# A convolution, attention and expert kernel: routing by half images instead of whole ones

## The edit

Every routing is done for 16 tiles (half an image) at a time, in buffers half as wide, so there are eight routings of 28 chained steps instead of four of 30. The first half of image b is routed in the drain of its own second half: its logits are read and its experts picked between the last statistics, its rank products follow the image's last logits, and it is published then. The second half is routed in the key batches of the next image, from reading the logits to publishing, so that nothing is left behind the diagonal weights. A publication is followed by 32 sends. For the last image, 32 sends follow the routing of its first half; of the other 32, five come ahead of the results and 27 in nine rounds, three a round.

```diff
@@ -42,6 +42,7 @@
 X_IN = 16 * PT
 PER_STAGE = 32
 SGRP = 4
+NTH = NT // 2
 PAIRS = TILES // 2
 ROUNDS = PAIRS // XRING
 
@@ -161,17 +162,17 @@
         assert t0 <= ring0
 
...
@@ -283,9 +284,10 @@
 
             return 3 if mixed(1, b) else 0
 
-        def rank_banks(b):
-
-            return (7, 7) if mixed(1, b + 1) else (1, 0)
+        def rank_places(r):
+
+            first = 1 if r >= 2 * B - 3 else 7
+            return (ps[:, first, 0:NTH * E], ps[:, 7, 0:NTH * E]), first == 7
 
         def kind_rows(j):
 
@@ -618,11 +620,13 @@
                 nc.gpsimd.indirect_dma_start(rows_dram[:, :], bass.IndirectOffsetOnAxis(ap=slot[:, b % 2, k, t:t + 1], axis=0),
                                              tokrows[:, b % 2, t], None).then_inc(sm(f"scattered{b % 2}{t // per}"), 16)
 
-            for b in range(B - 1):
-                pause(pool, sm("routed"), b + 1)
-                for k in range(TOP):
-                    for t in range(NT):
-                        send(b, k, t)
+            def places(h):
+                return [(k, t) for k in range(TOP) for t in range(h * NTH, (h + 1) * NTH)]
+
+            for r in range(2 * B - 1):
+                pause(pool, sm("routed"), r + 1)
+                for k, t in places(r % 2):
+                    send(r // 2, k, t)
 
 
             def store_results(rnd, u):
@@ -634,21 +638,21 @@
                         .then_inc(sm(f"y_stored{u}"), 16)
 
 
-            pause(pool, sm("routed"), B)
-            sends = iter([(k, t) for k in range(TOP) for t in range(NT)])
+            pause(pool, sm("routed"), 2 * B)
+            sends = iter(places(1))
 
             def send_next():
                 k, t = next(sends)
                 send(B - 1, k, t)
 
-            SEND_ROUNDS = 8
-            AT_ONCE = TOP * NT - SEND_ROUNDS * (XRING - 1)
+            SEND_ROUNDS = 9
+            AT_ONCE = TOP * NTH - SEND_ROUNDS * 3
             assert 0 <= AT_ONCE and SEND_ROUNDS < EARLY_ROUNDS - 1
             for _ in range(AT_ONCE):
                 send_next()
             for rnd in range(SEND_ROUNDS):
                 for u in range(XRING):
-                    if u:
+                    if u in (2, 4, 6):
                         send_next()
                     store_results(rnd, u)
             with pool.Fori(SEND_ROUNDS, ROUNDS) as rnd:
@@ -888,14 +892,21 @@
 
             first_half_pe(0, 1, nothing)
 
-            def ranks(b):
-
-                first, second = rank_banks(b)
-                pe.wait_ge(sm("picked"), b + 1)
-                nc.tensor.matmul(ps[:, first, :], mean_w[:], hb[:, :, :], start=True, stop=True).then_inc(sm("ranks_done"), 1)
-                if first == second:
-                    pe.wait_ge(sm("ranks_read"), b + 1)
-                nc.tensor.matmul(ps[:, second, :], lower[:], hb[:, :, :], start=True, stop=True).then_inc(sm("ranks_done"), 1)
+            def counts_of(r):
+
+                pe.wait_ge(sm("picked"), r + 1)
+                nc.tensor.matmul(rank_places(r)[0][0], mean_w[:], hb[:, :, :], start=True, stop=True).then_inc(sm("ranks_done"), 1)
+
+            def ranks_of(r):
+
+                if rank_places(r)[1]:
+                    pe.wait_ge(sm("ranks_read"), r + 1)
+                nc.tensor.matmul(rank_places(r)[0][1], lower[:], hb[:, :, :], start=True, stop=True).then_inc(sm("ranks_done"), 1)
+
+            def ranks(r):
+
+                counts_of(r)
+                ranks_of(r)
 
             def second_half_pe(b, earlier, convolve):
                 pe.wait_ge(sm("agg_kv_in"), b * 64 + 64)
@@ -922,6 +933,8 @@
 
                 def logits(n):
                     pe.wait_ge(sm("tnt_ready"), b * NB + n + 1)
+                    if n == NB // 2:
+                        pe.wait_ge(sm("logits_read"), 2 * b + 1)
                     for q in range(4):
                         t = 4 * n + q
                         last = nc.tensor.matmul(ps[:, 7, t * E:(t + 1) * E], tnt[:, q], gw[:], start=True, stop=True)
@@ -937,12 +950,15 @@
                         if 0 <= m < NB:
                             work(m)
 
-                attention_pe(pe, 1, b, convolve, None if earlier is None else lambda: ranks(earlier), along=(along_first, along_then))
+                attention_pe(pe, 1, b, convolve, None if earlier is None else lambda: ranks(2 * earlier + 1), along=(along_first, along_then))
                 for n in range(NB, NB + DEPTH):
                     along_first(n)
                     convolve(0, 2)
                     along_then(n)
+                    if n == NB + DEPTH - 1:
+                        counts_of(2 * b)
                     convolve(0, 2)
+                ranks_of(2 * b)
 
             first_half_pe(1, 2, convolve)
             first_half_pe(2, 3, convolve)
...
@@ -1150,9 +1166,9 @@
 
             first_half_act(0, 1, nothing)
 
-            def gates(b):
-
-                act.wait_ge(sm("gap_ready"), b + 1)
+            def gates(r):
+
+                act.wait_ge(sm("gap_ready"), r + 1)
                 nc.scalar.activation(gate[:, 1], gap[:, 0], ACT.Exp).then_inc(sm("exp_ready"), 1)
 
             def second_half_act(b, earlier, evacuate):
@@ -1189,12 +1205,13 @@
                         if 0 <= m < NB:
                             work(m)
 
-                attention_act(act, 1, b, evacuate, None if earlier is None else lambda: gates(earlier), along=(along_first, along_then))
+                attention_act(act, 1, b, evacuate, None if earlier is None else lambda: gates(2 * earlier + 1), along=(along_first, along_then))
                 for n in range(NB, NB + DEPTH):
                     if mixed(1, b):
                         along_first(n)
                     along_then(n)
                     evacuate(1)
+                gates(2 * b)
 
             first_half_act(1, 2, evacuate)
             first_half_act(2, 3, evacuate)
@@ -1233,7 +1250,7 @@
                 experts(PAIRS - 2 + u, u)
 
 
-        def attention_dve(dve, half, b, evacuate, between=None, ahead=None, along=None, later=None):
+        def attention_dve(dve, half, b, evacuate, between=None, ahead=None, along=None, own=None):
             nk = batches(half)
 
             for n in range(nk if half == 0 else 0):
@@ -1251,10 +1268,19 @@
             if half:
                 if between:
                     between[0]()
-                evacuate(nk // 2 + 1)
+                    between[1]()
+                evacuate(1)
                 if between:
-                    between[1]()
-                evacuate(nk - nk // 2 - 1)
+                    between[2]()
+                evacuate(nk // 2)
+                if between:
+                    for part in between[3:6]:
+                        part()
+                evacuate(1)
+                if between:
+                    for part in between[6:]:
+                        part()
+                evacuate(nk - nk // 2 - 2)
 
             dve.wait_ge(sm(f"kv_done{half}"), b * nk + nk)
             nc.vector.tensor_tensor(bd[:, 0:128], ps[:, 6, 0:128], head_mask[:], ALU.mult).then_inc(sm(f"bd_ready{half}"), 1)
@@ -1262,9 +1288,6 @@
                 .then_inc(sm(f"bd_ready{half}"), 1)
             if half:
                 evacuate(3)
-            if later and b == B - 1:
-                for part in later:
-                    part()
 
             def divided(m):
                 dve.wait_ge(sm(f"dn_ready{half}"), b * UNITS + m + 1)
@@ -1285,8 +1308,6 @@
             for n in range(NB):
                 divided(2 * n)
                 divided(2 * n + 1)
-                if later and b < B - 1 and n < len(later):
-                    later[n]()
                 if ahead is not None:
                     if n >= 2:
                         ln_out_dve(dve, ahead, n - 2)
@@ -1308,11 +1329,23 @@
                     along[0](NB - 3)
                 along[1](NB - 3)
                 evacuate(1)
-                for n in (NB - 2, NB - 1):
-                    along[0](n)
-                    along[1](n)
-                    evacuate(1)
+                if mixed(half, b):
+                    own[0]()
+                along[0](NB - 2)
+                along[1](NB - 2)
+                evacuate(1)
+                if mixed(half, b):
+                    own[1]()
+                else:
+                    own[0]()
+                along[0](NB - 1)
+                along[1](NB - 1)
+                evacuate(1)
+                for part in own[2:4] if mixed(half, b) else own[1:4]:
+                    part()
                 evacuate(2)
+                for part in own[4:]:
+                    part()
             if ahead is not None:
                 ln_out_dve(dve, ahead, NB - 2)
                 ln_out_dve(dve, ahead, NB - 1)
@@ -1388,7 +1421,7 @@
             def over_experts(v):
                 return v.rearrange("p (t a) -> p t a", a=1).broadcast_to(per_expert)
 
-            STEPS = 30
+            STEPS = 28
 
             def second_half_dve(b, earlier, evacuate):
                 def factors(n):
```

(136 more changed lines are left out.)

## The program it belongs to

```python
x = x + conv_ref(ln_c(x), ...)      # 1x1 qkv; 5x5 depthwise + grouped 1x1 makes agg; linear attention over both; 1x1 projection
t = to_tokens(x)                    # 4 x 4096 tokens of 128
n = ln_t(t)
logits = einsum("bsd,de->bse", n, gate_w) + gate_b
top_probs, top_idx = top_k(softmax(logits), 2)
top_probs = top_probs / sum(top_probs)
dispatch = sum(one_hot(top_idx, 16) * top_probs[..., None], axis=-2)
hidden = silu(einsum("bsd,edh->bseh", n, w1)) * einsum("bsd,edh->bseh", n, w2)   # 16 experts, 256 hidden
t = t + einsum("bseo,bse->bso", einsum("bseh,eho->bseo", hidden, w3), dispatch)
```

## Where the time went without the edit

| | before |
|---|---|
| time, median of 3 runs (lowest, highest) | 1526.43 us (1521.35, 1527.73) |
| the profiled execution's own time, its span | 1524.11 us, 1522.2 us |
| TensorE busy (matmuls) | 1285.7 us, 84% |
| VectorE busy | 672.7 us, 44% |
| ScalarE busy | 602.6 us, 40% |
| GpSimd busy | 594.7 us, 39% |
| mean granted TensorE clock | 0.931 |

### Its profile

One profiled execution on the slowest core, in us unless ns is written; L12 is line 12 of the kernel. 1 busy time (PEld: TensorE's weight loads), 2 busy tenths in 40 slices (PEclk: granted clock), 3 DMA queues, 4 the chain that ended last, 5 costly groups with the idle time before them and its releaser, 6 DMA issues.

```text
span 1522.2 us, 29612 instructions
## 1 busy us (share of the span) xinstructions
PE 1285.7 (84%) x8185; PEld 1100.2 (72%) x8186; DVE 672.7 (44%) x1944; ACT 602.6 (40%) x1343; POOL 594.7 (39%) x660
## 2 busy tenths in 40 slices
PE   5888988997898999999999965398887889999754
PEld 3564866786587788887887844287877889999732
DVE  5373244334422225445455465543333334444375
ACT  5453333333331224424424534154544556666400
POOL 6500200020000000007727777577777776666600
PEclk6999999999999999999999987599999999999955
DMA  7672596479389886577869416233333333333298
GB/s 66 178 253 85 169 281 179 128 224 261 116 237 290 269 263 187 179 254 232 244 197 306 150 51 215 60 98 102 85 85 85 87 92 88 84 87 80 54 344 317
DMA packets 224000, 257.35 MB, mean 169 GB/s; under 512 B 28804, under 2 KB 187146, under 8 KB 223017
## 3 DMA queue, kind: packets, MB, share of 16 engines
q1 hardware_dynamic: 207016, 222.43, 50.6%
q0 software_dynamic: 16896, 33.86, 6.5%
HBM read 153.88 MB, written 103.36 MB: 169 GB/s over the span
## 4 chain that ended last, share of the span: by engine, by line
PE 60%; DMA 11%; issue 8%; DVE 7%; POOL 6%; SPq 3%; ACT 3%; POOLq 0%; DVEq 0%; ACTq 0%
PE ps L868 19%; PE ps L988 9%; PE ps L881 6%; PE ps L998 4%; DMA arena<-conv_in 4%; PE ps L758 4%; POOL expert_out L631 3%; PE ps L774 3%; PE ps L792 3%; DMA pw_turned<-in_L_conv_w_pw_dram 2%; DMA arena<-expert_out 2%; PE ps L744 2%; POOL rows_dram L618 2%; PE ps L748 2%; PE ps L927 2%
## 5 line engine op out<-in xcount | busy, mean ns | idle before, releaser
L618 POOL DMA_INDIRECT rows_dram<-arena x256 | 250.7, 979 | 479.6 <-DVE arena L1496 367.5
L868 PE MATMUL ps<-arena 128*128 128x256 f32 x1536 | 387.5, 386 | 26.6 <-DMA arena<-conv_in 21.5
L868 PEld LDWEIGHTS ps<-arena 128*128 128x128 f32 x1536 | 286.1, 198 | 77.8 <-DMA arena<-conv_in 30.6
L631 POOL DMA_INDIRECT expert_out<-arena x272 | 268.4, 987 | 115.7 <-issue 93.4
L988 PE MATMUL ps<-arena 128*128 128x128 f32 x2176 | 268.5, 277 | 0.0
L988 PEld LDWEIGHTS ps<-arena 128*128 128x128 f32 x2176 | 255.1, 193 | 1.7 <-DVE arena L1585 0.5
L1585 DVE TENSOR_TENSOR arena<-arena,ps 128x512 f32<-128x512 f32 x136 | 93.6, 688 | 241.8 <-ACT arena L1211 238.4
L1216 ACT COPY arena<-arena 128x512 f32 x272 | 168.3, 619 | 61.1 <-DVE arena L1572 27.5
L1211 ACT ACTIVATE arena<-ps 128x512 f32<-128x512 f32 x136 | 81.2, 597 | 176.2 <-PE ps L988 175.4
L998 PE MATMUL ps<-arena 128*128 x1088 | 144.0, 275 | 0.4 <-issue 0.4
L591 POOL TENSOR_TENSOR x<-arena,cols 128x256 f32<-128x256 f32 x64 | 44.3, 743 | 236.4 <-DMA arena<-in_x_dram 236.4
(11 more groups left out here) (162 smaller groups left out, 1603.7 us busy)
## 6 DMA issues: line engine op xcount, KB each, us to landing
arena<-windows SPq DMA_DIRECT2D x192, 256.0 KB
conv_in<-arena SPq DMA_DIRECT2D x24, 1156.0 KB, 10.0
arena<-conv_in SPq DMA_DIRECT2D x192, 144.5 KB
conv_out<-arena SPq DMA_DIRECT2D x192, 128.0 KB
arena<-conv_out SPq DMA_DIRECT2D x24, 1024.0 KB, 7.7
arena<-rows_dram SPq DMA_DIRECT2D x272, 65.0 KB
arena<-expert_out SPq DMA_DIRECT2D x32, 512.0 KB, 5.3
arena<-in_x_dram SPq DMA_DIRECT2D x16, 512.0 KB, 4.9
```

The source lines that it names most:

```text
L618: nc.gpsimd.indirect_dma_start(rows_dram[:, :], bass.IndirectOffsetOnAxis(ap=slot[:, b % 2, k, t:t + 1], axis=0), tokrows[:, b % 2, t], No ...
L631: nc.gpsimd.indirect_dma_start(expert_out[:, :], bass.IndirectOffsetOnAxis(ap=xrow[:, u, k, C:C + 1].bitcast(I32), axis=0), yr[:, u % YRIN ...
L868: product = nc.tensor.matmul(ps[:, g % 2, 0:AG], band[:, u, dy * PT * BW * 2 + dx:(dy + 1) * PT * BW * 2:2], grid[:, dy:dy + GA, dx:dx + G ...
```

## On the chip

New time over old: 0.985, so faster.

| | before | after |
|---|---|---|
| time, median (lowest, highest) | 1527.08 us (1521.35, 1531.93), 4 runs | 1502.34 us (1495.43, 1505.40), 4 runs |
| ratio after / before | | 0.985, 95% interval 0.9811 to 0.9889 |
| the profiled execution's own time, its span | 1524.11, 1522.2 us | 1505.40, 1503.6 us |
| mean granted TensorE clock | 0.931 | 0.923 |

The account below looks back on a forecast made before the run. GpSimd's indirect DMAs were taken to bound the experts' first eight rounds, TensorE those without sends. From 1526.4 us, -30 (rounds), -1 (routing chain), -3 (last image) and +5 (mixed drains) gave 1497 us, range 1484 to 1514.

Parts of the forecast that it names:

- the main cause: Experts: GpSimd's indirect DMAs bound the first eight rounds; the change takes 32 sends out of them, net -30 us.
- The rounds: Experts: nine rounds of 16 stores and 3 sends take 220 us instead of 261, 40 less, 10 given back.
- The first store: Start of storing expert results: 32 sends occupy GpSimd until 989 us, five more until 996; 10 us booked with small waits.
- The routing chain ahead of the experts: Before the experts: operations fall from 0.69 to 0.4 us, but the second half queues about 9 us; -1 us.
- The last image's numerators: Last image: half of TensorE's 8.45 us wait moves into the third image's drain, the rest ahead of diagonal weights; -3 us.
- The drains of images 0 to 2: Mixed drains: picks fit a 5.45 us VectorE gap, but rank products and later evacuations cost some 2 us an image; +5.
- earlier sends shift DMA load, priced at nothing: Sends issued earlier by the halved routing: they shift DMA load, at a cost of nothing.

## Afterwards

### Why the prediction was right, and where its sizes were off

The prediction was 1497 us in a range of 1484 to 1514; the kernel took 1502.34 instead of 1527.08 us. The direction and the main cause were right.

**The main cause.** Once the third image (image 2) is routed, GpSimd's indirect DMAs follow each other at 1.26 to 1.30 us, and the rounds of experts wait for them (TensorE was busy for 84% of the time of the rounds with sends before, for 94% after). The change puts 29 of them, 37 us of issue, ahead of the first store instead of into the nine rounds (37 sends ahead instead of 8, 27 between instead of 56), and the room for them was idle time of GpSimd: the third image's sends end 29.9 us before the experts' first transposes instead of 8.6, since they too are published earlier in their image's course (960.9 to 990.8, before 970.3 to 978.9), and the gaps of 6.5 us at the publication and 5.3 us ahead of the first store are filled. Only 6.2 us were taken from the store itself. Shown by putting them back: with routing by halves kept and the last image's sends laid as before, the kernel took 1523.4 us, where the kernel before took 1517.0 and the kernel after 1500.5 on the same chip, and its first eight rounds took 240.4 us, as in the kernel before. Shown from the other side by giving the kernel before the new spacing alone: its nine rounds fell from 262.3 to 227.1 us, but with 37 sends ahead of the first store that store came 32 us later, and 3 us were left of the gain.

**The rounds.** The prediction reckoned 9 x 24.5 = 220 us against 261 before, 40 less, and gave 10 of it back because the first store would wait for the sends. Measured: 226.7 against 262.3, 35.6 less, and 6.2 us given back ahead of the first store. The two misses cancel, which is luck: -29.4 us, where -30 stood. A round of 16 stores and three sends took 25.2 us in the mean and not 24.5. Four of the nine did take 24.4 or 24.5; what the count of DMAs times their spacing leaves out is a set of GpSimd's copies of the second choice's data ahead of a send, 0.9 us each, two in these rounds, and waits for results, some 5 us in all, most of them in the second to fourth rounds. The prediction's count of the rounds before leaves out the copies as well: four of the eight took the 29.6 us of the count, four some 30.5. The first store was forecast for 996 us and came at 1009.95, and 12 us of these 14 are the later start of the experts (990.8 against 978.9), which comes from the stages ahead.

**The routing chain ahead of the experts.** Forecast -1 us; measured -0.1 from the last logits to the experts' first transposes. The halved operations fell from 0.69 to 0.42 us, here the logits read in the kernel after:

```profile
959.32 0.42 DVE L1477 TENSOR_TENSOR arena<-ps,gb 128x256 f32<-128x256 f32 x1
959.77 0.42 DVE L1467 TENSOR_REDUCE arena<-arena 128x16 f32<-128x256 f32 x1
960.22 0.42 DVE L1468 TENSOR_TENSOR arena<-arena 128x256 f32<-128x256 f32 x1
```

The second half's chain of them is shorter by 8.9 us (31.4 us from reading its logits to the experts' first transposes, before 40.3), but it starts 8.8 us later behind the last logits, as it queues behind the first half's rank, place and publish. The prediction had that queue, at about 9 us. Twice as many operations of 0.42 us make 0.84 where one of 0.69 stood; a chain cut in two is longer as a whole. The Trainium skill, "VectorE: DVE Perf Modes", section "The TRN2 errata — SBUF-src ops pay a fixed extra latency per instruction", has (N + 151) / 0.96 ns for a float32 tensor_tensor addition of N elements, measured at 512 (691 ns) and 2048; for 256 that makes 424 ns, an estimate. The traces agree with both, at 0.69 and 0.42 us.

**The last image's numerators.** Forecast -3 us, because VectorE no longer places and publishes behind the diagonal weights but the weights come later. Measured: the key batches 1.1 us longer, the diagonal weights 3.1 us later, the numerators up to the first projection 7.1 us shorter: -2.9 us. The wait of 8.45 us became one of 3.86, which stands ahead of the first numerators now:

```profile
884.84 1.13 PE L762 MATMUL ps<-arena 128*128 128x130 f32 x8
889.83 0.58 PE L778 MATMUL ps<-arena 128*128 128x144 f32 x1 [3.86 <-DVE arena L1287]
```

**The drains of images 0 to 2.** Forecast 2 us an image; the steps measured are smaller, and nearly the same in every trace with the routing by halves: the drain some 0.9 us longer (the last transposes of the normalised rows), the passage to the next image 0.86 (0.43 after image 2), the key batches of images 1 and 2 each 1.12 shorter. That is +2.5 us in all, not +5.

**The step that failed: "earlier sends shift DMA load, priced at nothing".** In image 1 the sends, now at the time of the loads of the convolved image, cost TensorE some 3 to 5 us: from its first numerators to its last projection passed 61.6 to 63.1 us in four traces with early sends, 57.7 to 60.1 in three with late ones (the kernel before, the same with the new spacing, and the kernel after with its first 32 sends held back), and 2.7 to 5.4 us lie between those with the same clock in that stretch. With the first 32 sends held back by 37 us and nothing else changed, it was 59.9 us, the waits for the convolution's inputs fell from 5.9 to 1.9 us, and from image 1's first keys to those of image 3 passed 227.5 us, against 230.3 to 232.5 in the four other traces with routing by halves. Image 2 shows no such loss (56.2 us after, 57.8 before), so the sum of the shifts is smaller than image 1's alone. The cost is shown in the time of these stretches only; what holding the sends gains in the whole time was not resolved (one run, 1502.9 us against 1527.0 for the kernel before on that chip).

**A term that was missing: the drain of the last image.** It took 4.4 us longer from the last projection to the last transposes in the profiled execution of the kernel after. Most of that can't be put down to the change: TensorE's granted clock fell to half at another point of the same work, in the kernel after during the last projection,

```profile
930.26 1.78 PE L796 MATMUL ps<-arena,wproj_t 128*128 128x512 f32 x2 [1.36 <-ACT arena L1095]
932.82 1.12 PE L922 MATMUL ps<-ident,x 128*128 128x128 f32 x4 [0.78 <-DVE x L1306]
```

in the kernel before 8.7 us after that projection:

```profile
930.69 0.80 PE L927 MATMUL ps<-gw,arena 128*128 128x16 f32 x3
931.33 1.09 PE L920 MATMUL ps<-ident,arena 128*128 128x128 f32 x4
```

The kernel before with only the spacing changed, whose code is the same up to there, took 15.8 us for it against 12.2 in the kernel before; the kernels with routing by halves took 12.9 to 16.9. About 1 us of it is the change's own: where TensorE ran at the low clock throughout, from the second set of transposes of x behind that projection (L922; before, L911) to the last transposes of the normalised rows passed 10.6 to 10.7 us in three traces with routing by halves (the kernel after twice, and the one with the last image's sends put back) and 9.6 in the kernel before with the new spacing. In between TensorE now waits for VectorE, which reads the first half's logits (L1477):

```profile
938.10 1.86 PE L940 MATMUL ps<-gw,arena 128*128 128x16 f32 x8 [0.85 <-DVE arena L1477]
```

That wait wasn't taken out by itself.

**The sum.** Put together, routing by halves costs 0.51% (0.24 to 0.79), 7.7 of 1517 us (6.4 by the medians), by the run that put the last image's sends back; the prediction had 1 us for all its terms outside the rounds. The traces account for some 4 to 6 us of that: 2.5 us in the drains and key batches, 3 to 5 for the loads, -2.9 in the last image and about 1 in its drain. What is left of the 7.7 stays unexplained and is within the interval. By these figures it is mostly that cost, and less the rounds, that leaves the kernel at 1502 and not at 1497 us. That the second halves began 3.8 us later in the profiled execution of after is not part of it: this start lay between 511 and 525 us in the seven traces of the two kernels and their variants, and 6 us apart in two whose code is the same up to there.

### What to carry to other kernels

Where an engine issues back to back through a stage, count its issues and their spacing, and ask of a change how many of them it moves into a time when that engine is idle; spreading them thinner within the stage or heaping them ahead of it gives back what it gains. Splitting a serial chain in two to publish half its result early is worth its doubled steps only for what waits on that half, here 29 sends that fitted into GpSimd's idle time, not for the chain itself. Work that starts earlier meets other traffic: look up the DMA share of the stretch into which it moves before pricing the shift at nothing.

### What the runs showed of the hardware

- An indirect DMA of 128 rows of 520 bytes costs GpSimd 1.26 to 1.27 us from start to start whether the DMA queues are full (share 1.01 from 685 to 705 us in the kernel after) or nearly idle (0.14 from 955 to 965 us). What the sends beside a full queue changed was TensorE's wait for the loads (5.9 us against 1.9 with the sends later), not GpSimd's spacing.
- The clock's fall in the last image comes at the same stage in every trace but not at the same instruction: the window of 920 to 930 us was granted 1.00 in the kernel before and 0.50 in the one with only the spacing changed. In both TensorE had been waiting in pieces since the key batches of that image (from 880 to 920 us busy for 5 to 9 of every 10 us). It costs about 3.7 us in this pair of traces, whose code is the same up to there.
